# Order of the first preparation: low-rank products, keys, values and distance hinges

## What was changed

The low-rank products get helpers of their own. Product 0 stays ahead of the turned context, product 1 goes behind it and ahead of the keys, products 2 to 5 go between pieces of the values. On ScalarE the four hinges ahead of the keys, the four between key copies and the eight between `Kt` copies become three behind the last key copy, two behind the last `Kt` copy, one behind each of nine value copies and two behind the last. On VectorE the hinges move behind the value projections, among the statistics of `x`, and beside the copies of the late products. GpSimd's dequantisation waits for all products.

```diff
+    def lora_bank(j):
+        return psum[:, (6 + j) if j < 2 else j, :]
+    def pe_lora(pe, j):
+        for k in range(KD):
+            ins = pe.matmul(lora_bank(j)[:, k * D:(k + 1) * D], la[:, j, k * P:(k + 1) * P], lbT[:, j, :], start=True, stop=True)
+        ins.then_inc(products_set_up, 1)
+    def dve_lora(dve, j):
+        dve.wait_ge(products_set_up, j + KD + 1 if j else 1)
+        dve.tensor_copy(WT[:, j, :, :].rearrange("p k o -> p (k o)"), lora_bank(j)).then_inc(products_kept, 1)
...
     def pe_setup(pe):
         pe.wait_ge(lora_landed, 32)
-        for n in range(NL * KD):
-            j, k = n // KD, n % KD
-            ins = pe.matmul(psum[:, 2 + j, k * D:(k + 1) * D], la[:, j, k * P:(k + 1) * P], lbT[:, j, :], start=True, stop=True)
-            if k == KD - 1:
-                ins.then_inc(products_set_up, 1)
+        pe_lora(pe, 0)
...
-        pe.wait_ge(products_kept, NL + KD)
+        pe_lora(pe, 1)
+        pe.wait_ge(products_kept, 1 + KD)
...
@@ pe_wide
         if late:
+            pe.wait_ge(products_kept, KD + 2)
             for v in range(VT_USES):
                 values(v)
+                if n == 0 and v % 2 and v // 2 + 2 < NL:
+                    pe.wait_ge(prep_kept_act, 3 * NTE - 2)
+                    pe_lora(pe, v // 2 + 2)
             pe.wait_ge(prep_kept_act, ACT_USES * (n + 1))
             turn_tile(0)
             turn_tile(1)
+            pe.wait_ge(products_kept, NL + KD)
             scores(0)
@@ act_wide
             for v in range(VT_USES):
                 values(v)
+                if between:
+                    between(4 * NTE + v)
@@ pool_dequantise
-        pool.wait_ge(products_kept, NL)
+        pool.wait_ge(products_kept, NL + KD)
@@ act_program
         def between(n):
-            if n % 2:
+            for _ in range({NTE - 1: 3, 4 * NTE - 1: 2, 4 * NTE + VT_USES - 1: 2}.get(n, n >= 4 * NTE)):
                 act_first_hinge(act, next(hinges))
-        for _ in range(4):
-            act_first_hinge(act, next(hinges))
@@ dve_program
         def between(t):
-            if t % 2:
+            if t == 2:
                 dve_first_hinge(dve, next(hinges))
-        for _ in range(4):
+        dve_wide_values(dve, 0, between)
+        for _ in range(2):
             dve_first_hinge(dve, next(hinges))
-        dve_wide_values(dve, 0, between)
         dve.wait_ge(x_landed, 48)
         for t in range(NT):
             dve.bn_stats(bn6[:, t, :], x[:, t, :]).then_inc(dve_step, 1)
             vs()
-            if t % 2 and t < 15:
+            if t >= 7 and t % 2:
                 dve_first_hinge(dve, next(hinges))
+            if t in (9, 13):
+                dve_lora(dve, 2 + t // 13)
         dve_aggregate(dve)
+        for j in range(4, NL):
+            dve_first_hinge(dve, next(hinges))
+            dve_first_hinge(dve, next(hinges))
+            dve_lora(dve, j)
         dve.wait_ge(tanh_made, 1)
         dve_root(dve)
         for t in range(2):
             dve_normed(dve, 0, x, t)
+        for _ in range(3):
+            dve_first_hinge(dve, next(hinges))
```

More of the change, by code:

```diff
@@ L331, in pe_setup @@
                          ident[0:CTX - P, 0:CTX - P]).then_inc(products_set_up, 1)
-        pe.wait_ge(products_kept, NL + KD)
+        pe_lora(pe, 1)
+        pe.wait_ge(products_kept, 1 + KD)
     def dve_setup(dve):
-        for j in range(NL):
-            dve.wait_ge(products_set_up, j + 1)
-            dve.tensor_copy(WT[:, j, :, :].rearrange("p k o -> p (k o)"), psum[:, 2 + j, :]).then_inc(products_kept, 1)
+        dve_lora(dve, 0)
         for k in range(KD):
-            dve.wait_ge(products_set_up, NL + k + 1)
+            dve.wait_ge(products_set_up, k + 2)
             dve.tensor_copy(ctxT[:, k, :], psum[:, k, 0:CTX]).then_inc(products_kept, 1)
+        dve_lora(dve, 1)
     def pool_clear_expanded(pool):
```

## The program it belongs to

```python
x = x + tanh(g_xattn[0]) * _L0_xattn_ref(_layernorm(x), ctx_1024, mask, wq, wk, wv, wo)
x = x + tanh(g_ffn[0])   * _L0_ffn_ref(_layernorm(x), qweights, scales, ..., lora_a, lora_b, ...)
x = x + tanh(g_xattn[1]) * _L1_xattn_ref(_layernorm(x), ctx_1024, fside, ...)
...
# _L0_xattn: 16 heads of 64
k = einsum('btd,dnh->btnh', ctx, wk); v = einsum('btd,dnh->btnh', ctx, wv)
weights = softmax(einsum('btnh,bfnh->bnft', k, q * 64 ** -0.5) + bias)
out = einsum('bfnh,nhd->bfd', einsum('bnft,btnh->bfnh', weights, v), wo)
# _L0_ffn: six linear layers, each with a low-rank product beside its quantised weight
w = (q / 7.5 - 1.0) * repeat(scale, 16);  y = x @ w.T + bias + (x @ la.T) @ lb.T
# _L1_xattn: bias of the distances, 32 hinges for each of its 4 layers
hbias = relu(dist[..., None] @ Wth + bth);  qs_bias = (hbias @ Wto + bto)[..., 0]
```

## Where the time went without the edit

| | us |
|---|---|
| time before, median of 3 | 3199.82 (3195.48 to 3206.68) |
| profiled execution, its own time | 3197.31 |
| its span | 3196.0 |
| TensorE matmul busy | 3018.0 (94%) |
| VectorE busy | 2118.5 (66%) |
| ScalarE busy | 1224.9 (38%) |
| GpSimd busy | 853.4 (27%) |

### One profiled run, no edit

One profiled execution on the slowest core, in us unless ns is written; L12 is line 12 of the kernel. 1 busy time (PEld: TensorE's weight loads), 2 busy tenths in 40 slices (PEclk: granted clock), 3 DMA queues, 4 the chain that ended last, 5 costly groups with the idle time before them and its releaser, 6 DMA issues.

```text
span 3196.0 us, 43627 instructions
## 1 busy us (share of the span) xinstructions
PE 3018.0 (94%) x16384; PEld 2219.3 (69%) x16384; DVE 2118.5 (66%) x3869; ACT 1224.9 (38%) x2357; POOL 853.4 (27%) x1302
## 2 busy tenths in 40 slices
PE   7999999999999999999999999899999988997996
PEld 5677877667767776777689989666666754555564
DVE  5996879557955885587378897784218777764113
ACT  4343332553355335523233323341224346662331
POOL 1305500100110010002156556450343231111554
PEclk9999999999999999999999999999999999998998
DMA  5200100010001000200032222003551011113533
GB/s 136 70 1 1 30 27 1 14 43 27 1 14 42 27 1 14 68 1 1 1 93 80 80 90 70 21 1 106 186 191 37 21 42 45 35 37 122 202 125 109
DMA packets 104614, 176.42 MB, mean 55 GB/s; under 512 B 27125, under 2 KB 75799, under 8 KB 99671
## 3 DMA queue, kind: packets, MB, share of 16 engines
q1 hardware_dynamic: 89527, 102.32, 10.3%
q0 software_dynamic: 14880, 71.33, 6.3%
HBM read 198.31 MB, written 17.56 MB: 68 GB/s over the span
## 4 chain that ended last, share of the span: by engine, by line
PE 76%; DVE 13%; issue 4%; ACT 3%; DMA 2%; POOL 2%; SPq 0%; DVEq 0%; ACTq 0%; POOLq 0%
PE psum L416 9%; PE psum L439 8%; PE psum L1423 7%; PE psum L1435 6%; PE psum L2557 6%; PE psum L1904 5%; PE psum L1859 5%; PE psum L2578 3%; PE psum L406 2%; PE psum L452 2%; PE psum L1144 2%; PE psum L747 2%; PE psum L2733 2%; PE psum L3158 2%; DVE psum L3416 1%
## 5 line engine op out<-in xcount | busy, mean ns | idle before, releaser
L416 PE MATMUL psum<-Vt,shared 128*128 128x256 f32 (+1 forms) x1600 | 361.7, 381 | 0.4
L439 PE MATMUL psum<-Kt,xnTt 128*128 128x512 f32 (+1 forms) x960 | 343.9, 508 | 0.5 <-ACT xnTt L524 0.5
L416 PEld LDWEIGHTS psum<-Vt,shared 128*128 128x128 f32 (+1 forms) x1600 | 297.8, 190 | 39.3 <-issue 1.2
L439 PEld LDWEIGHTS psum<-Kt,xnTt 128*128 128x128 f32 x960 | 179.9, 190 | 158.0 <-issue 153.1
L245 POOL TENSOR_SCALAR root_v<-meanvar 128x8 f32<-128x8 f32 (+3 forms) x19 | 8.6, 455 | 903.7 <-DVE meanvar L223 903.7
L1435 PEld LDWEIGHTS psum<-expert_w,prep 128*128 128x128 f32 x1024 | 194.6, 190 | 77.7 <-issue 57.4
L1435 PE MATMUL psum<-expert_w,prep 128*128 128x256 f32 x1024 | 240.8, 379 | 0.0
L1423 PE MATMUL psum<-weights,expert_w 128*128 128x512 f32 x512 | 240.3, 593 | 0.0
L3416 DVE CUSTOM_DVE_ANT_0 psum<-psum,expert_w 128x128 f32<-128x128 f32 (+7 forms) x256 | 191.5, 775 | 71.2 <-PE psum L3158 67.9
L1349 DVE SCALAR_TENSOR_TENSOR bias<-Kt,small,bias 128x1232 f32<-128x1232 f32 x96 | 149.2, 1554 | 129.8 <-ACT Kt L1333 128.5
L3305 ACT ACTIVATE prep<-psum 128x512 f32<-128x512 f32 (+3 forms) x384 | 167.0, 493 | 104.7 <-PE psum L3181 103.8
(11 more groups left out here) (516 smaller groups left out, 6703.0 us busy)
## 6 DMA issues: line engine op xcount, KB each, us to landing
weights<-in_L_ffn_w SPq DMA_DIRECT2D x32, 512.0 KB, 4.6
expert_w<-in_L_ffn_w SPq DMA_DIRECT2D x32, 512.0 KB, 4.6
expert_w<-in_L_xattn_Wf SPq DMA_DIRECT2D x16, 512.0 KB, 5.7
weights<-q_parts SPq DMA_DIRECT2D x32, 144.0 KB
weights<-k_parts SPq DMA_DIRECT2D x96, 48.0 KB
weights<-in_L_xattn_Wk SPq DMA_DIRECT2D x4, 1024.0 KB, 4.9
weights<-in_L_xattn_Wv SPq DMA_DIRECT2D x4, 1024.0 KB, 7.0
weights<-in_L_xattn_Wq SPq DMA_DIRECT2D x4, 1024.0 KB, 5.3
```

The source lines that it names most:

```text
L416: ins = pe.matmul(o_bank(t), probT[0:rows, t % 2, c, :], Vt[0:rows, t // TB, c, :], start=(c == 8), stop=(c == 7))
L439: ins = pe.matmul(flat[:, par * 3 * BANK + at:par * 3 * BANK + at + cols], xnTt[:, par, k, :], Kt[:, t // TB, k, src:src + cols], start=(k ...
```

## A guess before measuring

The start of the first scores was taken to set the end: 19 us gained at the key copies, part given back to the hinge chain, leaving 73.5 - 64.6, about 9 us. Predicted 3191 us, range 3184 to 3199.

## On the chip

The edit hardly moved the run time (-0.25%).

Over thirteen runs of each kernel the changed one takes 3190.62 us (3187.91 to 3197.56), the kernel before 3198.51 us (3193.93 to 3206.68). The ratio is 0.9975, with a 95% interval of 0.9967 to 0.9984: 8.0 us less, with 5.1 to 10.6 inside the interval. The profiled execution took 3189.76 us, its span is 3188.5 us. Busy times over the span hardly differ (VectorE 2119.3 us against 2118.5, ScalarE 1225.8 against 1224.9): work was moved, not removed.

What follows compares the result with a forecast made beforehand.

Steps and rivals of the forecast that it cites:

- Keys near 12 us, last key copy near 37: Preparation: four low-rank products off the front, TensorE not held for banks; keys from 19.29, last key copy from 56.5 us.
- Some 24 us of chain behind the key copies; scores at 64.6 us: VectorE from about 38.5 us: hinge 13 added near 62.7; ScalarE makes hinge 15, then copies tile 0; scores near 64.6 us.
- Whatever the scores gain should pass through to the end: Behind the scores' start (73.54 us before), tile loop and later stages are the same instructions, so the gain reaches the end.
- TensorE wait at the end of the preparation: Value passes and products: TensorE alone needs about 21 us from 37, then waits at the end.
- the way to the slower side: TensorE stopping between value blocks: 0.44 us a pass, 84 passes 37 us, scores near 77, end about 3203 us; slower 0.07.
- The dequantisation "nothing either way": GpSimd's dequantisation moves up with the tile loop and still overlaps it; given nothing either way.
- The predicted 9 us: Start of the first scores: 73.5 - 64.6, about 9 us gained of the 19 us at the last key copy.

## Looking back

### Why the prediction was nearly right: one lever with two halves, and errors of opposite sign

**The main cause, as measured.** The gain of 8 us (3198.51 to 3190.62) comes from both parts together: the hinges no longer block ScalarE's copies, and the keys start earlier. In the kernel before, ScalarE put hinges ahead of and between the copies that free TensorE's banks, and the third hinge could not start before VectorE had added the first, which waits for the mask until 22 us:

```profile
22.22 1.12 DVE L1291 TENSOR_SCALAR inner<-small 128x616 f32<-128x616 f32 x2 [2.98 <-DMA small<-in_mask_Bx1x1xS_ff]
24.90 2.95 ACT L1283 ACTIVATE inner<-fside,small 128x1232 f32<-128x1232 f32 x2 [7.69 <-DVE inner L1297]
```

With the products moved but the hinges left in place, TensorE began the keys at 11.63 us and then stood still for 11.24 us; the kernel took 3200.23 us, 3.3 us more than the kernel before beside it (ratio 1.0012, interval 1.0003 to 1.0021). With the hinges moved but the products left ahead of the keys, it took 3195.01 us, 1.9 us less, which is not clear of no change (0.9993, interval 0.9984 to 1.0002). Moving the hinges is what makes an early key count; starting the keys 7.1 us earlier (19.20 to 12.09 us) is then worth another 4.2 us at the first tile (73.53 to 69.32, one profiled execution of each).

**Keys near 12 us, last key copy near 37.** The forecast was that four low-rank products leave the front and that TensorE, no longer held for banks, then has the last copy of `Kt` made near 37 us. Right: 12.09 us and 35.88 us. The terms differed. The sixteen key and value projections were put at 0.95 us each from a row of six that took 6.25 us; that row gives 1.04, and it holds only the first ones. All sixteen took 10.62 us in the changed kernel, 0.66 each. Part of this was lost again, as VectorE's value copies stood behind hinge 0 and its mask and TensorE waited 2.30 us for them.

**Some 24 us of chain behind the key copies; scores at 64.6 us.** The forecast was that hinges 3 to 13, with VectorE's other work, take some 24 us behind the copies of `Kt`, and that ScalarE makes hinge 15 ahead of the copy that the scores wait for. The mechanism was right. The chain began 1.2 us sooner (37.29 us instead of 38.5) and was a little shorter: hinge 13 was added at 60.7 us (62.7 was predicted), hinge 15 ended at 62.1, the scores began at 62.54 us, 11.0 us earlier and not 9. Moving ScalarE's last two hinges behind the tile copies shows the chain at work: the scores then started 1.6 us after the last value copy instead of 5.0, and the kernel took 3183.68 us (ratio to before 0.9957, interval 0.9942 to 0.9972; the changed kernel's interval, 0.9967 to 0.9984, overlaps it).

**"Whatever the scores gain should pass through to the end".** This step failed. Of the 11.0 us, 2.3 went at once, because TensorE's pause directly ahead of the scores grew from 0.24 us to 3.70 and the first scores ran at a granted clock of 0.50, then 0.88 (6.78 us instead of 4.44). The prediction had TensorE wait at the end of the preparation, but gave this wait no price. It named a slow TensorE only as the way to the slower side, between the value pieces; there the clock stayed at 1.00, and it fell in the pause behind them. With fifteen filler multiplications (the identity by itself, into a free bank) in that pause the scores took 4.45 us at a granted clock of 1.00, with the same share of the DMA engines, and the kernel 3186.68 us (ratio to before 0.9964, interval 0.9951 to 0.9978). The kernel before had such a stretch too, at another place: behind a pause of 3.58 us its value pieces ran from 58.35 to 63.00 us at a granted clock of 0.63. The change moved the pause from there to the scores.

**The dequantisation "nothing either way".** GpSimd's dequantisation was expected to move up with the tile loop and to cost nothing more. This step failed too: by the trace it cost about 1.0 us net. The scales' transfers wait for the last value piece, which came 15.8 us earlier (56.21 against 71.99 us), while the loop came only 8.7 us earlier; so GpSimd's work now meets VectorE already in tile 0. VectorE's starts on tiles 0, 1 and 4 were at 77.98, 87.13 and 122.11 us before, and are at 69.32, 81.20 and 114.44 us: tile 0 takes 11.9 us instead of 9.15, tiles 1 to 3 give back 1.7, and the lead is 7.7 us at tile 4. In the changed kernel GpSimd begins at 71.10 us, and VectorE's operations beside it are longer:

```profile
70.80 1.44 DVE L624 TENSOR_REDUCE row<-shared 128x16 f32<-128x1232 f32 x1
71.10 0.63 POOL L1282 TENSOR_SCALAR prep<-expert_w 128x512 f32<-128x512 int32 x1 [14.21 <-DMA prep<-in_L_ffn_scales]
72.27 2.11 DVE L626 TENSOR_TENSOR shared<-shared,row 128x1232 f32<-128x1232 f32 x1
74.30 1.36 DVE L267 TENSOR_SCALAR xn<-x,meanvar,rstd 128x256 f32<-128x256 f32 x1
75.58 1.92 DVE L1312 SCALAR_TENSOR_TENSOR inner<-inner,small 128x1232 f32<-128x1232 f32 x1
```

The same three operations behind the reduction took 1.44, 0.41 and 1.49 us in tile 0 of the kernel before, where GpSimd was idle:

```profile
80.93 1.44 DVE L611 TENSOR_TENSOR shared<-shared,row 128x1232 f32<-128x1232 f32 x1
82.29 0.41 DVE L267 TENSOR_SCALAR xn<-x,meanvar,rstd 128x256 f32<-128x256 f32 x1
82.61 1.49 DVE L1297 SCALAR_TENSOR_TENSOR inner<-inner,small 128x1232 f32<-128x1232 f32 x1
```

The other runs fit: the later GpSimd begins in tile 0, the shorter the tile. With the hinges moved alone GpSimd begins 1.7 us into it and the tile takes 11.8 us, with the filler multiplications 4.6 and 10.2, with the last two hinges behind the tile copies 6.1 and 9.3; with the products moved alone it begins about when the tile ends, 9.0 us in, and the tile takes 9.15 as before. No run moved the dequantisation by itself, and the net over tiles 0 to 3 differs: 0.9 to 1.1 us lost where GpSimd begins 1.7 to 4.6 us in, 0.5 gained with the last two hinges behind.

**The sum.** 11.0 - 2.3 - 1.0 = 7.7 us at tile 4, against 7.9 between the medians. The predicted 9 us (3191 us) came close because the start of the scores was forecast 2 us too late and the two losses behind it, 3.3 us, were left out: that is in part luck. So is the agreement of 7.7 with 7.9. Behind tile 4 the lead of the two profiled executions drops to 5.8 us (at 1610 us of the kernel before) and ends at 7.5. One microsecond of the drop falls at the end of the first attention: behind a pause of 4.01 us in both, the last tile's output products took 4.87 us before and 5.89 in the changed kernel. With the hinges moved alone a lead of 3.6 us at the last tile was gone at the end (spans of 3196.0 and 3196.2 us). What makes single executions drift so was not tested.

### What to carry to other kernels

Starting an engine's work earlier was worth nothing here while the engine that frees its buffers did other, blocked work first: move both, or the second one first. When a preparation gets shorter, follow the gain through the next hand-over: look for the pause that it opens on TensorE (and what its granted clock does behind it) and for a transfer that now starts earlier and lands on another engine's busy stretch. Where two engines pass a chain back and forth ahead of a hand-over, put the chain's last links behind the hand-over if nothing there needs them: here that started the scores 3.4 us sooner.

### What the runs showed of the hardware

- TensorE's granted clock fell after short pauses. In the changed kernel, after pauses of 1.99 and 3.70 us with 0.66 us of turns between them, it was 0.50 for the next 4.2 us. In the kernel before it was 0.63 over 4.65 us of value pieces behind a pause of 3.58 us, and after pauses of 0.68 and 0.24 us around the turns of two tiles it stayed at 1.00. With the last two hinges behind the tile copies, after pauses of 1.99 and 0.34 us around the same turns, it was 0.65 and then 0.50. With the pause of 3.70 us filled it stayed at 1.00, though the one of 2.00 us ahead of the turns was left. The Trainium skill, "TensorE: Matmul & The Clock Gate", section "Part 1: The HAM clock gate", says that the throttled level is the default and that activity releases it; the trace agrees (0.50 behind an idle stretch, 1.00 with the pause filled).
- GpSimd and VectorE slowed each other where their work overlapped. GpSimd's power for the first inverse root took 2.94 us in the kernel before and with the products moved alone, with VectorE all but idle, and 4.13 us in the changed kernel and the three other runs, beside VectorE's hinges; the whole root took 7.4 us in the changed kernel instead of 4.5. VectorE's reductions kept their 1.42 to 1.44 us beside the dequantisation, while in tile 0 its operation on two arrays in SBUF (the scores and their row maxima) went from 1.44 to 2.11 us. The Trainium skill, "SBUF — State Buffer", section "Who interferes with whom", says that a VectorE instruction with two SBUF inputs contends with a GpSimd instruction that reads SBUF, and that a reduction does not; the trace agrees with these numbers. The normalisation of one tile, which reads one such array and two numbers for each row, went from 0.41 to 1.36 us beside it.
